# Inner layer of the graph blocks: four full passes of K, and the last 32 rows of four column groups side by side in TensorE's row groups

## The chip, the cores and the metric

The kernel runs on one core of a Trainium2 chip. The metric is device microseconds of one execution. All data are float32. TensorE (PE) runs each float32 matmul as two records in the trace, each with its own weight load; ScalarE is ACT, VectorE is DVE, GpSimd is POOL and SyncE is SP.

## The reference

6250 nodes with 256 features and 100000 edges with 96 features. Every node sums, maximizes and averages the features of the edges that point at it. A two-layer MLP works on the normalized node row, these three and a global row, which is the same for all nodes:

```python
h = jnp.concatenate([x, out1, out2, out3, u[batch]], axis=1)   # 256 + 96 + 96 + 96 (+ 64)
h = jax.nn.relu(h @ W1 + b1) @ W2 + b2                         # W1: 608 x 1024, W2: 1024 x 256
return h + x
```

out1 is the sum, out2 the maximum, out3 the mean. The result is added to x, normalized, and goes through a mixture of 16 experts (two per node, 256 to 512 to 256) and a last norm.

## The kernel before

VectorE scans the edges, sorted by target, in ten chunks from the last to the first (L1117 running sums, L1121 running maxima); SP stores each chunk's scans to DRAM and loads the next edges. That fills the time up to about 600 us.

Beside it run 25 steps of 250 nodes (`MACROS`, two tiles of `NT` = 125), from the last nodes to the first. In step i:

- POOL gathers (`gather`, L513 to L515) six tiles of scanned rows by index two steps ahead, then runs `add_rows` (L542: x1 = MLP output + residual), `residual`, `cut` (L520, which waits for the gathered rows of step i + 1), `norm1`, `join` (L524 to L528) and `norm2` (L547 to L552, which waits for the moments of x1 from ACT).
- PE runs `layer1` (L948 for the 256 node features, L950 for the three times 96 edge features): for each of eight groups of 128 hidden columns five matmuls into one of two PSUM banks, 3 and 4, by turns. Between them stands `router` of step i - 2 (L977). Then `turn` (L937, L939) transposes the rows of step i + 1, and `layer2` (L960) multiplies the eight ReLU tiles by W2 in two halves with `turn_x2` (L970) of step i - 1 between.
- ACT runs a fixed list, `gnn_step`: a ReLU behind each column group (L759, `relu`) and between them the moments of the next rows (L727, L732, `moments1`), `carry_in` (L710 to L718, which waits for the gathered rows and for L520), the store of x1 (L787), the moments of x1 (`moments2`, L768, L773), the masked neighbour rows (`mask_rows`, L742, L743, L746), the copies of the transposed rows (`take_turned`, L751 to L753) and of layer 2's output (`take_g`, L807).

Each engine's order is its program order; semaphores connect them. `h_psum` counts finished column groups, `h_ready` finished ReLUs, `turned` and `turned_out` the transposes and their copies, `g_psum` and `g_out` layer 2 and its copy. A ReLU frees the PSUM bank for the second next group.

After the steps come the routing (from about 790 us), 113 tiles of expert rows (about 880 to 1325 us; L1023, L1036 and L1044 on PE), and the final norm, in which PE alternates L1064 (K = 125, 512 columns) with L1066 (K = 1, two times 256 columns).

Of the kernel before, what the change touches and what calls it, by code (L numbers as in the profile page):

```python
# [87 lines left out]
def gnn_moe_kernel(nc, x, dst, edge_attr, u, gW1, gb1, gW2, gb2, gate_w, gate_b,  # L88
# [37 lines left out]
    HID_U = D + 3 * EF  # L126
    LINKS = [(lo, min(lo + 512, SLOTS)) for lo in range(0, SLOTS, 512)]
# [24 lines left out]
    with ExitStack() as ctx:  # L152
# [65 lines left out]
        W1a = a.take(3, HID, parts=EF)  # L218
# [13 lines left out]
        NB = [a.take(2, 3, EF, parts=NT) for _ in range(2)]  # L232
        XT = [a.take(DC, M) for _ in range(2)]
        AT = [a.take(3, M, parts=EF) for _ in range(2)]
# [128 lines left out]
        def _(sp):  # L363
# [12 lines left out]
            weight(W1a, gW1[D:D + 3 * EF, :].rearrange("(s f) h -> f s h", f=EF))  # L376
# [268 lines left out]
        def _(act):  # L645
# [103 lines left out]
            def take_turned(i, g, b):  # L749
                act.wait_ge(turned, i + 3)  # L750
                act.activation(XT[b], bank(0, 0, DC * M).rearrange("p (c n) -> p c n", c=DC), ACT.Identity)  # L751
                act.activation(AT[b][:, 0:2, :], bank(1, 0, 2 * M, EF).rearrange("p (s n) -> p s n", s=2), ACT.Identity)
                act.activation(AT[b][:, 2, :], bank(2, 0, M, EF), ACT.Identity).then_inc(turned_out, 1)  # L753

            def relu(i, g, hc):
                act.wait_ge(h_psum, i * HC + hc + 1)
                if hc == 0:
                    act.wait_ge(g_psum, i + 1)
                act.activation(H[:, hc, :], bank(3 + hc % 2, 0, M), ACT.Relu, bias=cbias[:, hc:hc + 1]).then_inc(h_ready, 1)  # L759
# [50 lines left out]
            def gnn_step(i, g, b):  # L810
# [3 lines left out]
                for hc in range(HC):  # L814
                    if more and hc in (1, 2):
                        moments1(*after(i, g, b), hc - 1)
                    if logit and hc == 2:
                        take_logits(i - 2)
                    if more and hc == 3:
                        carry_in(*after(i, g, b))  # L820
                    if norm and hc == 4:
                        store_x1(i - 1)
                    if norm and hc in (4, 5):
                        moments2(i - 1, hc - 4)
                    if more and hc == 6:
                        mask_rows(*after(i, g, b))
                    relu(i, g, hc)
                    if hc == 4 and (not isinstance(i, int) or i + 2 < MACROS):
                        act.wait_ge(residual_ready, 2 * i + 2)
                        load_x(i + 2, b)  # L830
# [76 lines left out]
        def _(pe):  # L907
            for sm, n in ((turned, 2), (turned_out, 1), (h_ready, 2), (g_psum, 1), (g_out, 1), (logits, 1), (x2_out, 1), (logits_out, 1),
# [21 lines left out]
            pe.wait_ge(ld_w, 8 * 16)  # L930

            def turn(i, g, b):
                pe.wait_ge(node_rows, i + 1)
                pe.wait_ge(turned_out, i + 1)
                for a in range(2):
                    for c in range(DC):
                        pe.transpose(bank(0, c * M + a * NT, c * M + (a + 1) * NT), XN[b][:, a, c * P:(c + 1) * P], ident[0:NT, 0:NT])  # L937
                    for s in range(3):
                        ins = pe.transpose(bank(1 + s // 2, s % 2 * M + a * NT, s % 2 * M + (a + 1) * NT, EF), NB[b][:, a, s, :], ident[0:NT, 0:NT])  # L939
                ins.then_inc(turned, 1)  # L940

            def layer1(i, g, b, between=None):
                pe.wait_ge(turned_out, i + 2)
                for hc in range(HC):
                    pe.wait_ge(h_ready, i * HC + hc + 1)
                    h = bank(3 + hc % 2, 0, M)
                    for c in range(DC):
                        pe.matmul(h, W1x[:, c, hc * P:(hc + 1) * P], XT[b][:, c, :], start=(c == 0), stop=False)  # L948
# [438 lines left out]
```

## Time and profile before

| | us |
|---|---|
| median of 3 runs (lowest to highest) | 1429.95 (1425.39 to 1429.99) |
| profiled execution | 1436.05 |
| its span | 1434.3 |
| PE busy in the span | 1237.5 (86%) |
| ACT busy | 643.3 (45%) |
| POOL busy | 797.7 (56%) |
| DVE busy | 844.1 (59%) |

The page's chain of waits is followed back from the last instruction; its shares are of the span. A timeline row has start, duration and, in brackets, how long the engine stood idle before it and who ended that. A row with a count merges instructions that follow each other without a gap. PE's busy time and the ends of its rows are modelled, so the distance between starts is the better measure of a matmul.

### The profile page before, as it was taken

What the parts mean: (1) busy time and instruction counts of PE and PEld (TensorE: products, weight loads), DVE (VectorE), ACT (ScalarE), POOL (GpSimd) and SP (SyncE); (2) the same over time, 40 slices, a digit from 0 to 9 for tenths busy, and PEclk for the clock granted to TensorE, in tenths of its full rate; (3) what the DMA queues carried; (4) which work ended last, traced back from release to release, by engine and by line L of the source; (5) the groups of instructions that cost most, each with busy time, mean ns of one, the idle gap of its engine ahead of it and who ended that gap; (6) DMA issues with size and microseconds to landing.
All of it is one profiled execution on the core that took longest, in us unless ns stands there. A gap on an engine that the chain in (4) does not pass through costs nothing.

```text
span 1434.3 us, 28757 instructions
## 1 busy us (share of the span) xinstructions
PE 1237.5 (86%) x6677; PEld 1070.2 (75%) x6678; DVE 844.1 (59%) x3007; ACT 643.3 (45%) x1919; POOL 797.7 (56%) x1060
## 2 busy tenths in 40 slices
PE   2006999999999999999999244999999999999899
PEld 1005888888888788888888233999999999998343
DVE  5989997998998998000000496343444344443786
ACT  5854556556566466566563100232323232332554
POOL 5775655656665565665651000667766776765122
PEclk7557999999999999999999668999999999999555
DMA  9976677777776746511110642222222222222883
GB/s 312 281 231 257 242 257 271 268 258 270 268 264 266 240 150 269 167 42 42 50 41 22 223 144 89 96 69 69 69 73 66 69 70 73 69 69 59 294 285 102
DMA packets 87180, 231.48 MB, mean 161 GB/s; under 512 B 22081, under 2 KB 34499, under 8 KB 86997
## 3 DMA queue, kind: packets, MB, share of 16 engines
q1 hardware_dynamic: 50113, 167.53, 32.6%
q0 software_dynamic: 26048, 43.47, 10.5%
q10 hardware_dynamic: 10964, 19.96, 4.1%
q14 instruction: 47, 0.39, 0.1%
q8 instruction: 8, 0.13, 0.0%
HBM read 116.42 MB, written 114.25 MB: 161 GB/s over the span
## 4 chain that ended last, share of the span: by engine, by line
PE 74%; DMA 7%; DVE 5%; issue 4%; POOL 4%; ACT 4%; POOLq 1%; DVEq 1%; ACTq 0%; SPq 0%; another core or an unknown queue 0%
PE ps L950 14%; PE ps L1036 14%; PE ps L1044 13%; PE ps L948 10%; PE ps L960 10%; DMA mem<-piece_carry,mem 4%; PE ps L1064 3%; PE ps L1066 3%; DMA mem<-in_dst_dram,mem 2%; PE ps L1023 2%; ACT mem L664 2%; DVE mem L1258 1%; PE ps L977 1%; POOL mem L513 1%; POOL mem L496 1%
## 5 line engine op out<-in xcount | busy, mean ns | idle before, releaser
L868 ACT ACTIVATE mem<-ps,mem 128x128 f32<-128x128 f32 x452 | 129.2, 368 | 375.6 <-PE ps L1036 369.6
L950 PE MATMUL ps<-mem 96*128 96x250 f32 x1200 | 290.0, 377 | 0.0
L950 PEld LDWEIGHTS ps<-mem 96*128 96x128 f32 x1200 | 229.3, 191 | 27.9
L1036 PEld LDWEIGHTS ps<-mem 128*128 128x128 f32 x1808 | 221.7, 194 | 6.7 <-DVE mem L1279 1.1
L1036 PE MATMUL ps<-mem 128*128 128x128 f32 x1808 | 222.5, 277 | 0.3 <-DVE mem L1279 0.3
L948 PE MATMUL ps<-mem 128*128 128x250 f32 x800 | 207.0, 381 | 8.7 <-ACT mem L759 7.3
L1044 PE MATMUL ps<-mem 128*128 x904 | 213.8, 379 | 0.5 <-issue 0.5
L1117 DVE TENSOR_TENSOR_SCAN mem<-ps,mem 128x80 f32<-128x80 f32 x960 | 208.0, 306 | 0.3
L1121 DVE TENSOR_TENSOR_SCAN mem<-ps,mem 128x80 f32<-128x80 f32 x960 | 207.8, 314 | 0.0
L614 POOL DMA_INDIRECT expert_rows<-mem x113 | 138.2, 1223 | 113.6 <-issue 93.2
L960 PE MATMUL ps<-mem 128*125 128x256 f32 x800 | 180.9, 379 | 0.6 <-ACT mem L759 0.6
L1044 PEld LDWEIGHTS ps<-mem 128*128 128x128 f32 x904 | 163.0, 190 | 18.3 <-issue 0.7
L948 PEld LDWEIGHTS ps<-mem 128*128 128x128 f32 x800 | 151.5, 192 | 28.4 <-ACT mem L759 9.2
L960 PEld LDWEIGHTS ps<-mem 128*125 128x125 f32 x800 | 146.1, 188 | 20.9 <-ACT mem L759 1.0
L759 ACT ACTIVATE mem<-ps,mem 128x250 f32<-128x250 f32 x200 | 93.1, 466 | 130.0 <-PE ps L950 120.7
L1292 DVE TENSOR_TENSOR mem<-ps,mem 128x256 f32<-128x256 f32 x113 | 48.0, 425 | 169.1 <-PE ps L1044 163.3
L1207 DVE TENSOR_TENSOR mem<-mem 125x800 f32<-125x800 f32 x1 | 1.0, 992 | 225.1 <-ACT mem L800 225.1
L1285 DVE COPY mem<-mem 128x1024 f32 x113 | 78.5, 694 | 85.0 <-issue 81.0
L608 POOL DMA_INDIRECT mem<-x_normed,mem x113 | 113.8, 1007 | 24.1 <-issue 16.1
L937 PE MATMUL ps<-mem 125*128 125x125 f32 x100 | 19.4, 276 | 91.5 <-ACT mem L746 91.5
L513 POOL DMA_INDIRECT mem<-run_max,mem x50 | 63.4, 1267 | 47.3 <-issue 45.9
L937 PEld LDWEIGHTS ps<-mem 125*128 125x128 f32 x100 | 13.4, 144 | 93.8 <-issue 91.5
(203 smaller groups left out, 1709.6 us busy)
## 6 DMA issues: line engine op xcount, KB each, us to landing
run_sum<-mem SPq DMA_DIRECT2D x40, 960.0 KB
run_max<-mem SPq DMA_DIRECT2D x40, 960.0 KB
mem<-in_edge_attr_dram SPq DMA_DIRECT2D x36, 960.0 KB
mem<-in_L_ffn_w_dram SPq DMA_DIRECT2D x32, 512.0 KB
mem<-expert_rows SPq DMA_DIRECT2D x22, 512.0 KB, 5.6
x_rows<-mem ACTq DMA_DIRECT2D x25, 256.0 KB, 2.0
x_normed<-mem ACTq DMA_DIRECT2D x25, 256.0 KB
mem<-in_x_dram ACTq DMA_DIRECT2D x24, 256.0 KB
```

Source lines behind the costliest of these rows:

```text
L608: pool.indirect_dma_start(out=XG[b], out_offset=None, in_=x2_d, in_offset=bass.IndirectOffsetOnAxis(slot_now[b], 0)).then_inc(xg_got[b], 16)
L614: pool.indirect_dma_start(out=ya_d, out_offset=bass.IndirectOffsetOnAxis(into_now[b], 0), in_=YO[b], in_offset=None).then_inc(yo_stored[b] ...
L759: act.activation(H[:, hc, :], bank(3 + hc % 2, 0, M), ACT.Relu, bias=cbias[:, hc:hc + 1]).then_inc(h_ready, 1)
L868: ins = act.activation(hT[b][:, c, :], bank(2 + b, c * P, (c + 1) * P), ACT.Relu, bias=eb1c[:, bass.ds(e, 1), c])
L948: pe.matmul(h, W1x[:, c, hc * P:(hc + 1) * P], XT[b][:, c, :], start=(c == 0), stop=False)
L950: ins = pe.matmul(h, W1a[:, s, hc * P:(hc + 1) * P], AT[b][:, s, :], start=False, stop=(s == 2))
L960: ins = pe.matmul(bank(5, a * D, (a + 1) * D, NT), H[:, hc, a * NT:(a + 1) * NT], W2[:, hc, :], start=(hc == 0), stop=(hc == HC - 1))
L1036: ins = pe.matmul(bank(2 + b, f * P, (f + 1) * P), w1now[b][:, c, f * P:(f + 1) * P], XgT[b][:, c, :], start=(c == 0), stop=(c == DC - 1))
L1044: ins = pe.matmul(bank(6 + b, 0, D), hT[b][:, c, :], w(c * D, D), start=(c == 0), stop=(c == FC - 1))
L1117: ins = dve.tensor_tensor_scan(out=Sb[:, ::-1, f], data0=keep[b][:, ::-1], data1=Eb[b][:, ::-1, f], initial=0.0, op0=ALU.mult, op1=ALU.add)
L1121: ins = dve.tensor_tensor_scan(out=Eb[b][:, ::-1, f], data0=bound[b][:, ::-1], data1=Eb[b][:, ::-1, f], initial=-FMAX, op0=ALU.min, op1=AL ...
L1285: dve.tensor_copy(w1now[b].rearrange("p c f -> p (c f)"), wexp[:, bass.ds(e, 1), 0:DC * FF].rearrange("p o w -> p (o w)")).then_inc(w1_sta ...
```

## The change

K of layer 1 is 256 + 288 = 544 = 4 × 128 + 32. The three 96-row blocks of neighbour features are now laid end to end: two full blocks of 128, and a rest of 32. The weights of the rest (`W1r`) are stored for four column groups in the four 32-partition strips, and the 32 features of the rest are written four times side by side (`NB`), so that the transposed tile `AT[:, 2]` holds them in each strip. A column group takes four full matmuls into its own bank; after four groups come their four rests, each from its own strip. Eight column groups are two such quads. The banks are 2, 3, 4, 5 and then 5, 2, 3, 4; bank 5 is also layer 2's. The third transposed block moves to bank 6, which the logits and x2 use, so `turn` waits for old logits and `turn_x2` for the copies. ACT's ReLUs come as two runs of four, and its other work is regrouped around them.

```diff
+    REST = 3 * EF - 2 * P
+    QUAD = P // REST
+    H_BANKS = ((2, 3, 4, 5), (5, 2, 3, 4))
+    RELUS = ((3, 0, 1, 2), (4, 5, 6, 7))
...
-            weight(W1a, gW1[D:D + 3 * EF, :].rearrange("(s f) h -> f s h", f=EF))
+            weight(W1a, gW1[D:D + 2 * P, :].rearrange("(s f) h -> f s h", f=P))
+            for n in range(QUAD):
+                weight(W1r[REST * n:REST * (n + 1)], gW1[D + 2 * P:HID_U, :].rearrange("r (q n h) -> n r q h", n=QUAD, h=P)[n])
...
-                    act.activation(NB[b][:, a, 0:2, :], RAW[b][:, a, :, :], ACT.Identity, scale=has[:, j])
-                    act.activation(NB[b][:, a, 2, :], RAW[b][:, a, 0, :], ACT.Identity, scale=rch[:, j])
+                    act.activation(NB[b][:, a, 0:2 * EF], RAW[b][:, a, :, :].rearrange("p s f -> p (s f)"), ACT.Identity, scale=has[:, j])
+                    act.activation(NB[b][:, a, 2 * EF:2 * P], RAW[b][:, a, 0, 0:EF - REST], ACT.Identity, scale=rch[:, j])
+                    act.activation(NB[b][:, a, 2 * P:3 * P].rearrange("p (n r) -> p n r", n=QUAD), spread(RAW[b][:, a, 0, EF - REST:EF], 1, QUAD),
+                                   ACT.Identity, scale=rch[:, j])
...
+            def relu(i, q):
+                act.wait_ge(h_psum, i * HC + (q + 1) * QUAD)
+                if q == 0:
                     act.wait_ge(g_psum, i + 1)
-                act.activation(H[:, hc, :], bank(3 + hc % 2, 0, M), ACT.Relu, bias=cbias[:, hc:hc + 1]).then_inc(h_ready, 1)
+                for hc in RELUS[q]:
+                    act.activation(H[:, hc, :], bank(H_BANKS[q][hc - q * QUAD], 0, M), ACT.Relu, bias=cbias[:, hc:hc + 1]).then_inc(h_ready, 1)
...
+                if norm:
+                    store_x1(i - 1)
+                if more:
+                    moments1(*after(i, g, b), 0)
+                    moments1(*after(i, g, b), 1)
+                    carry_in(*after(i, g, b))
+                relu(i, 0)
+                if logit:
+                    take_logits(i - 2)
+                if norm:
+                    moments2(i - 1, 0)
+                    moments2(i - 1, 1)
...
+                if more:
+                    mask_rows(*after(i, g, b))
+                relu(i, 1)
...
             def turn(i, g, b):
                 pe.wait_ge(node_rows, i + 1)
                 pe.wait_ge(turned_out, i + 1)
+                if not isinstance(i, int) or i >= 3:
+                    pe.wait_ge(logits_out, i - 1)
...
+                for q in range(HC // QUAD):
+                    for n in range(QUAD):
+                        hc = q * QUAD + n
+                        h = bank(H_BANKS[q][n], 0, M)
+                        if q:
+                            pe.wait_ge(h_ready, (i + 1) * HC + n + 1)
+                        elif n < QUAD - 1:
+                            pe.wait_ge(h_ready, i * HC + QUAD + n + 2)
+                        else:
+                            pe.wait_ge(g_out, i + 1)
+                        for c in range(DC):
+                            pe.matmul(h, W1x[:, c, hc * P:(hc + 1) * P], XT[b][:, c, :], start=(c == 0), stop=False)
+                        for s in range(2):
+                            pe.matmul(h, W1a[:, s, hc * P:(hc + 1) * P], AT[b][:, s, :], start=False, stop=False)
+                    for n in range(QUAD):
+                        pe.matmul(bank(H_BANKS[q][n], 0, M), W1r[REST * n:REST * (n + 1), q, :], AT[b][REST * n:REST * (n + 1), 2, :],
+                                  start=False, stop=True).then_inc(h_psum, 1)
+                    if between and q == 0:
+                        between()
...
                 for a in range(2):
                     for hc in range(HC):
+                        if a == 0 and (hc == 0 or hc > QUAD):
+                            pe.wait_ge(h_ready, (i + 1) * HC + max(hc, QUAD) + 1)
...
             def turn_x2(r):
                 pe.wait_ge(x2_rows, r + 1)
                 pe.wait_ge(logits_out, r + 1)
+                if not isinstance(r, int) or r + 2 < MACROS:
+                    pe.wait_ge(turned_out, r + 4)
```

On PE, the place around the router in the steps' loop read before (L948 and L950 layer 1, L977 router):

```order
L948 MATMUL ps<-mem 128x250 [waits h_ready]
L948 MATMUL ps<-mem 128x250
L950 MATMUL ps<-mem 128x250 x3
L977 MATMUL ps<-mem 125x16 [waits x2_turned_out]
L977 MATMUL ps<-mem 125x16 x3
L945 REGISTER_ALU
L948 MATMUL ps<-mem 128x250 [waits h_ready]
```

There the router followed the second of eight groups. Now it stands behind the first quad (L969 and L971 are the full passes, L973 the rests, L1002 the router):

```order
L969 MATMUL ps<-mem 128x250 [waits g_out]
L969 MATMUL ps<-mem 128x250
L971 MATMUL ps<-mem 128x250 x2
L973 MATMUL ps<-mem 128x250 x4
L1002 MATMUL ps<-mem 125x16 [waits x2_turned_out]
L1002 MATMUL ps<-mem 125x16 x3
L963 ISA
L969 MATMUL ps<-mem 128x250 [waits h_ready]
```

The fifth group behind it waits for the first ReLU of the quad, and that ReLU for all four rests. On ACT, the end of the carry block and what followed it (L716 and L718 carry, L759 ReLU, L787 store of x1, L768 moments of x1):

```order
L716 ACTIVATE mem<-mem 125x192 [waits pick_step]
L717 REGISTER_ALU
L718 ACTIVATE mem<-mem 125x192 [waits pick_step]
L756 REGISTER_ALU
L759 ACTIVATE mem<-ps,mem 128x250 [waits h_psum]
L787 REGISTER_ALU [waits x1_ready]
L787 ISA
L787 DMA x1_rows<-mem 128x512
L768 ACTIVATE mem<-mem 125x256 [waits norm2_rstd_ready,x1_ready]
```

The ReLU there was the fourth of the step; three stood ahead of the block. Now (L723 and L725 carry, L769 ReLU, L810 logits, L778 moments of x1):

```order
L723 ACTIVATE mem<-mem 125x192 [waits pick_step]
L724 REGISTER_ALU
L725 ACTIVATE mem<-mem 125x192 [waits pick_step]
L765 ISA
L769 ACTIVATE mem<-ps,mem 128x250 [waits g_psum,h_psum]
L769 ACTIVATE mem<-ps,mem 128x250 x3
L810 REGISTER_ALU [waits logits]
L810 ISA
L810 ACTIVATE mem<-ps 125x32
L778 ACTIVATE mem<-mem 125x256 [waits norm2_rstd_ready,x1_ready]
```

The carry block stands ahead of the first ReLU, the store of x1 ahead of both, at the step's start.

## Rows read from the trace of the kernel before

**Rows 1.** The page's chain of waits, share of the span by line
```profile
PE ps L950 14%; PE ps L1036 14%; PE ps L1044 13%; PE ps L948 10%; PE ps L960 10%; DMA mem<-piece_carry,mem 4%; PE ps L1064 3%; PE ps L1066 3%; DMA mem<-in_dst_dram,mem 2%; PE ps L1023 2%; ACT mem L664 2%; DVE mem L1258 1%; PE ps L977 1%; POOL mem L513 1%; POOL mem L496 1%
```

**Rows 2.** Timeline of PE in one step: start, duration, engine, line, operation, count
```profile
606.75 1.01 PE L948 MATMUL ps<-mem 128*128 128x250 f32 x4
...
610.98 0.95 PE L977 MATMUL ps<-mem 128*125 128x16 f32 x8
611.77 1.09 PE L948 MATMUL ps<-mem 128*128 128x250 f32 x4
...
624.55 0.38 PE L937 MATMUL ps<-mem 125*128 125x125 f32 x2
...
625.62 3.62 PE L960 MATMUL ps<-mem 128*125 128x256 f32 x16
...
632.96 1.01 PE L948 MATMUL ps<-mem 128*128 128x250 f32 x4
```

**Rows 3.** Timeline of ACT in the same step
```profile
609.14 0.47 ACT L759 ACTIVATE mem<-ps,mem 128x250 f32<-128x250 f32 x1 [1.43 <-PE ps L950]
609.51 0.41 ACT L727 ACTIVATE mem<-mem 125x256 f32<-125x256 f32 x1
...
612.58 0.19 ACT L732 ACTIVATION_READ_ACCUMULATOR mem<-mem 125x1 f32 x1
...
621.23 0.36 ACT L743 ACTIVATE mem<-mem 125x96 f32<-125x96 f32 x1
```

**Rows 4.** Timeline of POOL in the same step
```profile
612.28 0.60 POOL L520 TENSOR_TENSOR mem<-mem 125x192 f32<-125x192 f32 x1
...
620.57 0.19 POOL L547 TENSOR_SCALAR mem<-mem 125x2 f32<-125x2 f32 x1 [1.55 <-ACT mem L773]
...
634.24 1.28 POOL L542 TENSOR_TENSOR mem<-mem 125x512 f32<-125x512 f32 x1
```

**Rows 5.** Stretches: length, busy of PE, PEld, DVE, ACT, POOL, PEclk, DMA, GB/s
```profile
23.00:27.00 4.00, 4.00 (x18) 3.97 (x18) 4.00 (x20) 3.97 (x11) 3.13 (x3) 0.50 1.05 327
487.00:488.00 1.00, 1.00 (x4) 0.76 (x4) 1.00 (x6) 0.80 (x3) 0.40 (x1) 0.50 0.28 43
607.00:624.00 17.00, 17.00 (x86) 15.30 (x85) 0.00 (x0) 12.20 (x38) 10.08 (x16) 1.00 0.13 39
1344.00:1348.00 4.00, 4.00 (x8) 1.63 (x6) 3.74 (x13) 3.19 (x7) 1.27 (x1) 0.50 0.99 333
```

**Rows 6.** Timeline at two late landings: step starts (L948), L520, ReLU, PE
```profile
364.35 1.01 PE L948 MATMUL ps<-mem 128*128 128x250 f32 x4
...
373.89 0.60 POOL L520 TENSOR_TENSOR mem<-mem 125x192 f32<-125x192 f32 x1 [4.23 <-DMA mem<-piece_carry,mem]
...
391.40 0.80 PE L948 MATMUL ps<-mem 128*128 128x250 f32 x3
...
470.53 0.80 PE L948 MATMUL ps<-mem 128*128 128x250 f32 x3
...
482.71 0.59 POOL L520 TENSOR_TENSOR mem<-mem 125x192 f32<-125x192 f32 x1 [6.70 <-DMA mem<-piece_carry,mem]
...
484.86 0.45 ACT L759 ACTIVATE mem<-ps,mem 128x250 f32<-128x250 f32 x1
...
485.36 0.90 PE L948 MATMUL ps<-mem 128*128 128x250 f32 x3 [3.21 <-ACT mem L759]
...
501.89 0.80 PE L948 MATMUL ps<-mem 128*128 128x250 f32 x3
```

**Rows 7.** Timeline of PE in the final stage
```profile
1342.84 2.04 PE L1064 MATMUL ps<-mem 125*125 125x512 f32 x2 [5.73 <-DVE mem L1347]
1344.81 2.07 PE L1066 MATMUL ps<-mem 1*125 1x256 f32 x4
1346.81 2.07 PE L1064 MATMUL ps<-mem 125*125 125x512 f32 x2
```

**Rows 8.** Timeline of PE in the setup: matmuls of one column
```profile
23.52 3.57 PE L925 MATMUL ps<-mem 64*128 64x1 f32 x16
```

More of the change, by code:

```diff
@@ L217, in gnn_moe_kernel @@
         W1x = a.take(DC, HID)
-        W1a = a.take(3, HID, parts=EF)
+        W1a = a.take(2, HID)
+        W1r = a.take(2, P)
         W2 = a.take(HC, D)
@@ L231, in gnn_moe_kernel @@
         RAW = [a.take(2, 2, EF, parts=NT) for _ in range(2)]
-        NB = [a.take(2, 3, EF, parts=NT) for _ in range(2)]
+        NB = [a.take(2, 3 * P, parts=NT) for _ in range(2)]
         XT = [a.take(DC, M) for _ in range(2)]
-        AT = [a.take(3, M, parts=EF) for _ in range(2)]
+        AT = [a.take(3, M) for _ in range(2)]
         H = a.take(HC, M)
@@ L813, in gnn_step @@
                 logit = not isinstance(i, int) or i >= 2
[L814 to L830, printed above, removed]
+                if norm:
[10 more added lines that the diff above has]
+                    moments2(i - 1, 1)
+                if not isinstance(i, int) or i + 2 < MACROS:
+                    act.wait_ge(residual_ready, 2 * i + 2)
+                    load_x(i + 2, b)
+                if more:
+                    mask_rows(*after(i, g, b))
+                relu(i, 1)
                 if more:
@@ L907, in _ @@
         def _(pe):
-            for sm, n in ((turned, 2), (turned_out, 1), (h_ready, 2), (g_psum, 1), (g_out, 1), (logits, 1), (x2_out, 1), (logits_out, 1),
+            for sm, n in ((turned, 2), (turned_out, 1), (h_ready, HC), (g_psum, 1), (g_out, 1), (logits, 1), (x2_out, 1), (logits_out, 1),
                           (hot_used, 2), (x2_turned, 1), (xt_psum, 2), (xt_ready, 2), (h2_ready, 2), (y_psum, 2), (y_ready, 2)):
@@ L943, in layer1 @@
                 pe.wait_ge(turned_out, i + 2)
[L944 to L948, printed above, removed]
-                    for s in range(3):
-                        ins = pe.matmul(h, W1a[:, s, hc * P:(hc + 1) * P], AT[b][:, s, :], start=False, stop=(s == 2))
-                    ins.then_inc(h_psum, 1)
-                    if between and hc == 1:
+                for q in range(HC // QUAD):
[16 more added lines that the diff above has]
+                    if between and q == 0:
                         between()
             def layer2(i, g, b, between=None):
-                pe.wait_ge(h_ready, i * HC + HC + 2)
-                pe.wait_ge(g_out, i + 1)
                 for a in range(2):
                     for hc in range(HC):
+                        if a == 0 and (hc == 0 or hc > QUAD):
+                            pe.wait_ge(h_ready, (i + 1) * HC + max(hc, QUAD) + 1)
                         ins = pe.matmul(bank(5, a * D, (a + 1) * D, NT), H[:, hc, a * NT:(a + 1) * NT], W2[:, hc, :], start=(hc == 0), stop=(hc == HC - 1))
```

12 lines of the change are left out of this document (5 added, 7 removed).

## The prediction

> **What bounds the kernel now.** I read the page's chain of waits first: matmul lines lead it, and L950 (14%), L948 (10%) and L960 (10%) are the two layers of the graph blocks [rows 1]. The stage is 25 steps of 250 nodes. So next comes the PE timeline of one undisturbed step [rows 2]. It runs from 606.75 to 632.96, 26.21 us, without an idle note. Two column groups of layer 1, 20 matmul records, take 610.98 − 606.75 = 4.23, so a record takes 0.2115 us and layer 1 takes 80 of them, 16.92 us. The router takes 0.79, the ten transposes 1.07, layer 2 with the turn of x2 7.34. ScalarE and GpSimd both have idle notes in the same step [rows 3, 4]. PE is the bound there at full granted clock [rows 5]. A shorter layer 1 shortens the step unless one of the others becomes late.
>
> The exception is a step whose gathered edge rows land late. GpSimd's L520 waits for them. I took all 25 starts of L520 against the step's first L948. They are normally 5 to 6.6 us into the step; in seven steps they are 11.7, 7.2, 9.5, 9.5, 9.2, 12.2 and 8.2 us in. Two of the seven are shown [rows 6]: at 9.54 the step takes 27.05 instead of 26.21, and at 12.18 it takes 31.36, with PE idle for 3.21 and then at half clock for a while [rows 5]. The steps so lengthened lost 4.6, 0.8, 0.8, 0.5 and 5.1, together 11.8 us.
>
> **Full passes.** Of 80 records 16 belong to the last 32 rows of K (2 for each of 8 column groups); 64 stay as full passes, 64 × 0.2115 = 13.54 us.
>
> **Rests.** Four groups of 32 rows, two records each, every group in its own row group of TensorE. Nothing in the trace runs two row groups at once. From above: one after another, 8 × 0.2115 = 1.69 a quad. From below: all at once, the two records of one group, 0.42. I take a value between. The program issues both records of a group before the next group's, and matmuls start in program order. The second record of a group needs the same rows as its first, so it starts when that ends; the next group's first can run beside it. That makes five record times, 1.06 a quad, 2.12 a step. It is also near what eight weight loads need one behind another: the router's eight records with 16 columns are hardly anything but loads and take 0.79 [rows 2].
>
> The Trainium skill ("TensorE: Matmul & The Clock Gate", Measured speedup vs the span model) gives 3.07 times for four tiles of K=32 and 512 columns; by it a quad would be 1.69 / 3.07 = 0.55, and the sum below 25 us lower before late rows take some back. No row here shows it.
>
> **Changes of the tile size.** The final stage alternates K=125 with K=1, which the program issues in a 32-row tile [rows 7]. Between changes 1024 matmul columns stream, each record two passes, 1.707 us at 1.2 GHz; the blocks take 1.97 to 2.00. So a change costs 0.27 to 0.29 at a granted clock of 0.50 [rows 5]: the next weights are not loaded ahead. Here there are four a step, at full clock. From above 0.29 each. From below: a load-bound record took 3.57 / 16 = 0.223 at clock 0.50 [rows 8] and 0.79 / 8 = 0.099 at 1.00, so if all of it scales alike 0.13. I take 0.16, near the lower end, since load and array share that clock: 0.64 a step.
>
> The Trainium skill ("TensorE: Matmul & The Clock Gate", LDWEIGHTS) has a load take as long as its columns at 1.2 GHz, whatever the array's clock. By that the load's part would not shrink, a change would stay near 0.29, and the sum would be 13 us higher, at no gain. The two load-bound rows, 0.223 against 0.099, speak against it.
>
> Layer 1 comes to 13.54 + 2.12 + 0.64 = 16.30, 0.62 less than now; over 25 steps **−15.5 us**.
>
> **The order on ScalarE.** Before, eight ReLUs each followed their column group and small work lay between. Now four come only after the first quad, and everything ahead of them must be done: the store of x1, both moment passes and the carry block. Counted from the step's start: GpSimd's gathers end 1.28 in (634.24 − 632.96) [rows 4]; its add is done at about 2.9, and ScalarE's store waits for that. The two moment passes took at most 3.26 with a ReLU between them (609.51 to 612.77) [rows 3], so they end by 6.2. GpSimd's L520 begins at 5.5 and frees the carry block, whose ReLU starts 2.15 after L520 (482.71 to 484.86) [rows 6]: 7.7. The quad ends at 32 × 0.2115 + 0.16 + 1.06 = 7.99, and the ReLU that PE needs starts some 0.3 later, as L759 at 609.14 after the group that ended at 608.86. So ScalarE is in time, by 0.5 us. The router and one change, 0.95 us, lie on PE behind the quad and cover this ReLU (0.47 and its signals). In steps 0 and 1 there is no router: +0.6 for step 1.
>
> The second half: the four last ReLUs follow at a spacing of 0.37 (609.14 to 609.51) [rows 3] beside the transposes (1.07) and layer 2's first five passes, which don't need the last three. The copies of transposed rows slip by some 0.4; what waits behind them, the turn of x2, stands in the middle of layer 2, eight passes later. The new wait of the transposes for the old logits is met some 5 us earlier. The two added mask copies (like L743, 0.36) lie on ScalarE's slack, but before the first transposes PE waits for ScalarE: +0.7 once. The four added weight loads go out on SP before the first chunk of edges is stored, and PE first needs them when that wait ends, so they cost nothing; on SP nothing that is waited for stands behind them in that time but the loads of small parameters, needed later still.
>
> **Late rows.** This is the price. The carry block used to stand before the fourth ReLU, and PE got past it to the sixth column group. Now it stands before the first one. PE resumes 2.65 after L520 (482.71 to 485.36) [rows 6], and after the new quad it could go on at 7.99 + 0.16 + 0.79 + 0.1 = 9.04. A step is lengthened when L520 starts later than 6.4 in; now it is only from about 8.7 (9.54 costs 0.84). Against that GpSimd issues sooner. Its chain starts at L547, 13.82 into the step, once ScalarE's moments of x1 are done; those (2.5 us, like the passes above without the ReLU) now end at 8.3 + 4 × 0.37 + 0.2 + 2.5, about 12.5, 1.2 sooner, while the step is 0.6 shorter: the gathers go out 0.6 to 0.7 sooner in the next step. With 0.7 taken off the seven, what exceeds 6.4 is 4.6, 0.1, 2.4, 2.4, 2.1, 5.1 and 1.1, together 17.8: **+6.0** over today's 11.8. Step 0, by the same list, starts L520 10.4 us in and has no router for cover; it would lose 4.2 instead of 2.8: +1.4.
>
> **The sum**: −15.5 + 0.6 + 0.7 + 6.0 + 1.4 = −6.8. The stages behind only move. The profiled execution took 1436.05; it would take 1429.3. It lies 6.1 above the median of the runs, 1429.95, so I forecast a median of 1423.
>
> **Rivals.**
> A. The forecast; with the change of tile size at 0.13 to 0.22 and late rows a few us either way it spans 1414 to 1432.
> B. Row groups overlap more fully. Quads at 0.42 save another 2 × 0.64 × 25 = 32 us, at 0.86 (eight loads) 10. A shorter step meets late rows earlier, by up to 1.9 us in six of the steps, which takes back up to 11. Middle: 1402. For it: nothing but the data rows keep the groups apart. Against: program order and the shared weight path. By the Trainium skill's 3.07 (named above) the time would lie in this case.
> C. The change doesn't do what it says: rests run one behind another. Then +0.63 × 50 = 32 us on the sum, of which later steps give back 8 by meeting fewer late rows: 1447. For it: no two records overlap anywhere in this trace. Against: they all used the same rows.
> D. Slower by late rows. Nine bursts of edge traffic pass while the steps run, and the carry block now stands ahead of all ReLUs. If each burst hits a step as the worst one did (5.15 us), nine cost 46 instead of 11.8, and the total is −15.5 + 2.7 + 34.6 = +22: 1452. It makes the kernel measurably slower once the nine lose over 3.5 us on average. For it: GpSimd's issue moves against the bursts when the step gets shorter. Against: all but two of the nine cost less than 1 us today.
>
> **How the numbers follow.** A 0.58, B 0.17, C 0.14, D 0.11. A measurement tells about 0.5%, 7 us, from nothing; A's middle lies on that border. Faster: half of A (0.28) and B, 0.45. Same: 0.28 of A and 0.02 of C, 0.30. Slower: 0.25. The range reaches to the middles of B and C, 1402 to 1449.
>
> **What would show it.** In an undisturbed step after 600 us: the step at 25.6 instead of 26.21; four rests from the first to the next full pass in about 1.06 + 0.32 (0.55 for B, 2.0 for C), with a start to start spacing near 0.2 between a group's two records and near 0 between a group's second and the next one's first. Before 600 us: ScalarE idle at the carry block and PE idle before the fifth column group in about seven steps, 18 us in all. I would be wrong on the order if ScalarE made PE wait there in steps whose rows are in time, and on the clock if its row showed less than 1.00 after 600 us.

## The result, and the profile after

The changed kernel takes 1422.08 us in the median of 19 runs (1413.34 to 1427.29), the kernel before 1425.74 in the median of 19 (1419.48 to 1433.55). The ratio over all runs is 0.9961 with an interval of 0.9943 to 0.998. The medians lie 3.7 us apart and the means 5.5, so the change is some 0.4% faster: clear of noise, and inside the 0.5% that the forecast called no change. The forecast was 1423. It came out close because errors of opposite sign met: a far larger gain in the matmuls, a far larger loss by late rows, and, last, how far a profiled execution lies above its median.

The profiled execution took 1423.21 us, 12.8 less than the profiled one of before. That one lay 10 above the median of its 19 runs and this one 1, so the two profiles differ by more than the kernels do. The page's counterpart of [rows 1] begins like this; L969 and L971 are the full passes of layer 1, L973 its rests, L983 layer 2:

```profile
span 1421.5 us, 28692 instructions
...
PE 1201.3 (85%) x6677; PEld 1015.0 (71%) x6678; DVE 848.0 (60%) x3007; ACT 645.1 (45%) x1969; POOL 795.2 (56%) x1060
...
PE 54%; DVE 33%; DMA 4%; issue 4%; POOL 2%; ACT 1%; DVEq 1%; SPq 0%; POOLq 0%; ACTq 0%
PE ps L1061 14%; PE ps L1069 14%; DVE mem L1142 12%; DVE mem L1146 12%; PE ps L983 5%; PE ps L969 5%; PE ps L971 5%; PE ps L1089 3%; PE ps L1091 3%; PE ps L1048 2%; DVE mem L1162 2%; DVE mem L1283 1%; DMA mem<-piece_carry,mem 1%; DMA mem<-in_edge_attr_dram 1%; DVE mem L1167 1%
...
L969 PE MATMUL ps<-mem 128*128 128x250 f32 x800 | 214.1, 391 | 27.2 <-ACT mem L769 25.7
```

Two things differ. The chain now runs through VectorE's scans (L1142, L1146) for a quarter of the span, where it ran through PE in the 25 steps: the rows that the gathers bring come from these scans. This share rests on one place. The chain passes from the steps to the scans at the gather that GpSimd issues at 465.48, which SP's signal that a chunk is stored released; below it stands the same gather of another step, with no such wait:

```profile
465.48 1.33 POOL L520 DMA_INDIRECT mem<-run_max,mem  x1 [1.61 <-SPq L408]
```

```profile
409.81 1.33 POOL L520 DMA_INDIRECT mem<-run_max,mem  x1 [1.47 <-issue]
```

The wait was worth 0.14 us, so the quarter of the span doesn't say that the scans limit the steps. And PE is idle 25.7 us before L969 on account of ScalarE's ReLU, L769; before, its first layer waited 7.3 for it. The steps come in two kinds.

An undisturbed step, PE's timeline of the changed kernel (start, duration, engine, line, operation, count; [rows 2] shows the same step of before):

```profile
606.54 1.01 PE L969 MATMUL ps<-mem 128*128 128x250 f32 x4
...
612.46 1.01 PE L971 MATMUL ps<-mem 128*128 128x250 f32 x4
613.39 0.70 PE L973 MATMUL ps<-mem 32*128 32x250 f32 x8
614.03 1.04 PE L1002 MATMUL ps<-mem 128*125 128x16 f32 x8
614.92 1.09 PE L969 MATMUL ps<-mem 128*128 128x250 f32 x4
...
621.86 0.70 PE L973 MATMUL ps<-mem 32*128 32x250 f32 x8
622.49 0.43 PE L950 MATMUL ps<-mem 125*128 125x125 f32 x2
...
623.62 3.62 PE L983 MATMUL ps<-mem 128*125 128x256 f32 x16
...
630.96 0.80 PE L969 MATMUL ps<-mem 128*128 128x250 f32 x3
```

The step takes 630.96 − 606.54 = 24.42 instead of 26.21: 1.79 less, where 0.62 was forecast. The eight records of the rests start at 613.39 and the router starts at 614.03, 0.64 later.

A step with late rows, whose counterpart is in [rows 6]; first PE's timeline:

```profile
417.43 1.01 PE L969 MATMUL ps<-mem 128*128 128x250 f32 x4
...
424.92 1.04 PE L1002 MATMUL ps<-mem 128*125 128x16 f32 x8
430.21 2.03 PE L969 MATMUL ps<-mem 128*128 128x250 f32 x4 [4.25 <-ACT mem L769]
432.04 1.87 PE L971 MATMUL ps<-mem 128*128 128x250 f32 x4
```

ScalarE's timeline in the same step, from the last of its moments to the ReLUs:

```profile
422.94 0.19 ACT L739 ACTIVATION_READ_ACCUMULATOR mem<-mem 125x1 f32 x1
427.63 0.64 ACT L717 ACTIVATE mem<-mem 125x96 f32<-125x96 f32 x2 [4.51 <-DMA mem<-piece_carry,mem]
...
429.71 1.53 ACT L769 ACTIVATE mem<-ps,mem 128x250 f32<-128x250 f32 x4
```

GpSimd's last gather ahead of it, and its wait for the gathered rows (L527 is the L520 of before):

```profile
417.50 1.21 POOL L522 DMA_INDIRECT mem<-piece_carry,mem  x1 [0.30 <-issue]
...
427.56 0.59 POOL L527 TENSOR_TENSOR mem<-mem 125x192 f32<-125x192 f32 x1 [4.99 <-DMA mem<-piece_carry,mem]
```

And stretches of it: length, busy time of PE, PEld, DVE, ACT and POOL, granted clock, DMA share and GB/s, as in [rows 5]:

```profile
424.00:425.00 1.00, 1.00 (x11) 0.40 (x9) 1.00 (x7) 0.00 (x0) 0.00 (x0) 1.00 1.04 361
428.00:429.00 1.00, 0.00 (x0) 0.00 (x0) 1.00 (x6) 0.97 (x5) 0.83 (x3) 0.89 0.11 46
430.00:436.00 6.00, 5.79 (x15) 4.79 (x16) 6.00 (x30) 5.04 (x19) 3.25 (x7) 0.53 0.74 301
```

The gathers are issued no later than in other steps: the last one ends 1.28 us in, in step 19 1.08. But the gathered rows land 10.13 us into the step (427.56 − 417.43). ScalarE, done with its moments, stands at the carry block, L717, with all ReLUs behind it. PE finishes the router and has nothing left for 4.25 us. It resumes 2.65 after L527, and then works at the lower of its two clock levels (0.53 of full speed) until about 436. The step lasts 31.47: 7.05 too long, of which 4.25 is idle and 2.8 the clock. While the gather is out, the DMA engines move 361 GB/s in the stretch shown, most of it SP's edge traffic.

All 25 steps, from such rows (start of L527 counted from the step's first L969):

| step | period | L527 in | PE idle before 5th group |
|---|---|---|---|
| 0 | 32.38 | 11.08 | 4.67 |
| 3 | 31.37 | 10.73 | 4.86 |
| 7 | 31.41 | 9.67 | 3.79 |
| 9 | 25.37 | 6.66 | 0.79 |
| 11 | 31.47 | 10.13 | 4.25 |
| 13 | 30.39 | 9.30 | 3.42 |
| 17 | 28.21 | 7.83 | 1.95 |
| 10, 15, 16 | 24.95 to 25.16 | 5.58 to 5.80 | 0.37 to 0.58 |
| the others | 24.26 to 24.47 | 4.69 to 5.28 | 0 to 0.67 |

In the late steps from step 3 on, idle is L527's start less 5.88: 10.13 − 4.25, 9.67 − 3.79, 6.66 − 0.79; in step 0, which has no router, less 6.41. The first 24 steps take 627.49 us: 24 × 24.42 = 586.1 and 41.4 of excess, 25.7 of it idle time of PE and 15.7 lower clock. Before, they took 641.71: 24 × 26.21 = 629.0 and 12.7 of excess. So 43 us were gained and 28.7 given back, 14.2 net. The steps begin 3.2 later than before, the last step gives its 1.8: 12.8 in all, the difference of the two profiled executions. Between the medians, 3.7 apart, more was given back than in this pair, since a usual execution of before has less excess than the profiled one.

### The profile page after: what moved, and what is told of

Read it like the earlier page. It is cut to its first block, busy times and chain, and to the rows that moved or that the text cites. A ratio compares the mean times of both kernels' runs of the same rounds, so it can differ in the third digit from the quotient of the medians.

```text
span 1421.5 us, 28692 instructions
## 1 busy us (share of the span) xinstructions
PE 1201.3 (85%) x6677; PEld 1015.0 (71%) x6678; DVE 848.0 (60%) x3007; ACT 645.1 (45%) x1969; POOL 795.2 (56%) x1060
## 4 chain that ended last, share of the span: by engine, by line
PE 54%; DVE 33%; DMA 4%; issue 4%; POOL 2%; ACT 1%; DVEq 1%; SPq 0%; POOLq 0%; ACTq 0%
PE ps L1061 14%; PE ps L1069 14%; DVE mem L1142 12%; DVE mem L1146 12%; PE ps L983 5%; PE ps L969 5%; PE ps L971 5%; PE ps L1089 3%; PE ps L1091 3%; PE ps L1048 2%; DVE mem L1162 2%; DVE mem L1283 1%; DMA mem<-piece_carry,mem 1%; DMA mem<-in_edge_attr_dram 1%; DVE mem L1167 1%
## 5 line engine op out<-in xcount | busy, mean ns | idle before, releaser
L969 PE MATMUL ps<-mem 128*128 128x250 f32 x800 | 214.1, 391 | 27.2 <-ACT mem L769 25.7
L1061 PEld LDWEIGHTS ps<-mem 128*128 128x128 f32 x1808 | 221.8, 194 | 5.7
L1142 DVE TENSOR_TENSOR_SCAN mem<-ps,mem 128x80 f32<-128x80 f32 x960 | 207.9, 303 | 0.3
L971 PE MATMUL ps<-mem 128*128 128x250 f32 x800 | 208.1, 383 | 0.0
L1146 DVE TENSOR_TENSOR_SCAN mem<-ps,mem 128x80 f32<-128x80 f32 x960 | 207.8, 308 | 0.0
L969 PEld LDWEIGHTS ps<-mem 128*128 128x128 f32 x800 | 156.2, 198 | 47.5 <-ACT mem L769 27.4
L983 PE MATMUL ps<-mem 128*125 128x256 f32 x800 | 180.9, 379 | 0.7 <-ACT mem L769 0.7
L1069 PEld LDWEIGHTS ps<-mem 128*128 128x128 f32 x904 | 163.0, 190 | 18.3 <-issue 0.7
L971 PEld LDWEIGHTS ps<-mem 128*128 128x128 f32 x800 | 156.8, 196 | 19.8
L983 PEld LDWEIGHTS ps<-mem 128*125 128x125 f32 x800 | 146.2, 188 | 21.0 <-ACT mem L769 1.1
L950 PE MATMUL ps<-mem 125*128 125x125 f32 x100 | 20.7, 289 | 94.4 <-ACT mem L755 94.4
L769 ACT ACTIVATE mem<-ps,mem 128x250 f32<-128x250 f32 x200 | 77.0, 467 | 49.9 <-PE ps L973 49.8
L520 POOL DMA_INDIRECT mem<-run_max,mem x50 | 63.3, 1265 | 47.3 <-issue 43.6
L950 PEld LDWEIGHTS ps<-mem 125*128 125x128 f32 x100 | 11.5, 144 | 102.2 <-issue 102.2
```

The costliest lines, as they stand in the source:

```text
L769: act.activation(H[:, hc, :], bank(H_BANKS[q][hc - q * QUAD], 0, M), ACT.Relu, bias=cbias[:, hc:hc + 1]).then_inc(h_ready, 1)
L971: pe.matmul(h, W1a[:, s, hc * P:(hc + 1) * P], AT[b][:, s, :], start=False, stop=False)
L983: ins = pe.matmul(bank(5, a * D, (a + 1) * D, NT), H[:, hc, a * NT:(a + 1) * NT], W2[:, hc, :], start=(hc == 0), stop=(hc == HC - 1))
L1061: ins = pe.matmul(bank(2 + b, f * P, (f + 1) * P), w1now[b][:, c, f * P:(f + 1) * P], XgT[b][:, c, :], start=(c == 0), stop=(c == DC - 1))
L1069: ins = pe.matmul(bank(6 + b, 0, D), hT[b][:, c, :], w(c * D, D), start=(c == 0), stop=(c == FC - 1))
L1142: ins = dve.tensor_tensor_scan(out=Sb[:, ::-1, f], data0=keep[b][:, ::-1], data1=Eb[b][:, ::-1, f], initial=0.0, op0=ALU.mult, op1=ALU.add)
```

## The experiments

**The rests one behind another.** Do the row groups really run side by side? All rests take their rows from the same 32, so six of the eight column groups get the rest of another group's weights (not seven, as the expectation has it: the first group of each quad keeps its own); the instructions are the same in number and size.

```diff
-W1r[REST * n:REST * (n + 1), q, :], AT[b][REST * n:REST * (n + 1), 2, :],
+W1r[0:REST, q, :], AT[b][0:REST, 2, :],
```

> All eight rests of a step read the weights and features of the first 32-partition strip, so that no two of them are in different row groups; the values for seven of the eight column groups are then those of the wrong weights, all counts, sizes and orders are as in the changed kernel. Theory A (the four row groups run at once): without it a quad takes 8 records of 0.2115 plus the two changes of tile size, about 2.0 us from the end of the last full pass to the next pass, against 0.73 in the changed kernel; an undisturbed step takes 24.42 + 2 x 1.27 = 26.96 us, and the kernel is some 15 to 35 us slower than before (26.96 against 26.21 a step, plus late gathers). Rival (a record of a 32-row tile is short by itself, whether or not others run beside it): the quad stays at 0.73 and the step at 24.4, the time like the changed kernel's.

Measured: 1457.96 us (4 runs, 1449.58 to 1460.84), ratio to the kernel before 1.0185, 1.0123 to 1.0247. PE's timeline of this kernel:

```profile
621.62 1.01 PE L971 MATMUL ps<-mem 128*128 128x250 f32 x4
622.56 1.95 PE L973 MATMUL ps<-mem 32*128 32x250 f32 x8
624.44 1.04 PE L1002 MATMUL ps<-mem 128*125 128x16 f32 x8
```

Here eight records and the way out take 1.88 (624.44 − 622.56). Eight at 0.2115 are 1.69, so 0.19 comes on top; ahead of the first record it is 622.56 − (621.62 + 4 × 0.2115) = 0.09. The 0.28 in all is what the two changes of tile size cost. Of the 0.19, 0.1 lies between the first record of the rests and the second, which start 0.315 apart where later ones start 0.21 apart, and 0.09 ahead of the router. With four row groups the same stretch took 0.64, and less 0.19 that is 0.45: about the two records of one group, 0.42. The changed kernel's trace says so record by record. These are the records at work in its quad at 613.50 to 613.60 and at 613.90 to 613.95:

```profile
613.39 0.49 PE L973 MATMUL ps<-mem 32*128 32x250 f32 x4
```

```profile
613.71 0.39 PE L973 MATMUL ps<-mem 32*128 32x250 f32 x4
```

The first records of all four groups start within 0.02 us, and the four second ones 0.315 later, again within 0.02. All four groups run at once, first and second records alike. The step with all rests in one row group measures 26.90, and 2 × 1.24 = 2.48 is its distance to 24.42. This settles the rests: without the row groups the change is a loss of some 31 us (1.8%) against the kernel before.

**Smaller edge loads.** Which traffic makes the gathers late? The loads of edges that go out while the steps run move a twentieth of their bytes, so the sums over edges are those of old data. Once on the changed kernel, once on the one before.

```diff
-            def load_edges(b, lo, first=0):
+            def load_edges(b, lo, first=0, part=1):
+                    t1 = t0 + (t1 - t0) // part
```

> The changed kernel with the loads of the edges of chunks 2 to 9 cut to a twentieth of their rows (same number of DMAs; the rest of the edge data is left out, so sums and maxima are of stale rows). Theory A (the gain of 1.8 us a step is given back where a gather lands in the burst of edge loads, because the carry block stands ahead of the quad's ReLUs): the five or six steps of 28 to 31.5 us fall to about 24.4 to 26, and the kernel is 25 to 35 us faster than before. Rival (the late landings come from the stores of the scans, or from the gathers' own length): the long steps stay and the time is within 6 us of the changed kernel's.

> The same cut of the edge loads in the kernel before. Theory A: its two long steps (30.85 and 31.36) and three of 26.7 to 27.05 fall to 26.2, so it gains about 8 to 12 us; the difference between this and the changed kernel with the same cut is then 24 x 1.8 = 43 us less the rest of the late steps, 30 to 43 us. Rival (the changed kernel's own late steps have another cause than the loads): the difference between the two stays near the 5 us measured.

Measured: 1416.18 (6 runs, 1414.93 to 1418.52; ratio 0.9913, 0.9877 to 0.9949) and 1424.69 (10 runs; 0.9985, 0.9958 to 1.0012). I had expected far more: 25 to 35 us of the first against the kernel before, and 8 to 12 of the second, whose gain is within noise. The first's long steps moved rather than went: steps 10, 12 and 14 now take 30.25 to 30.39, with L528 (the same instruction) 8.8 to 9.3 in and PE idle for 3 to 3.4, and step 0 takes 32.69. The 24 steps take 619.83, only 8 less. In the kernel before, with the same loads, step 0 takes 26.94, one step with L521 at 9.55 takes 27.15, and no other is longer than 26.3, though L521 starts up to 8.74 us in. So two things follow. The edge loads alone are not what delays the gathers; the stores of the scans' results use the same engines, but were not cut by themselves. And a landing 8.74 in is free before (26.26), while one 8.82 in costs the changed kernel 5.8 us (30.25): its shorter first quad and the earlier place of the carry block make the excess.

**Smaller pieces of edge traffic.** The loads and stores move the same bytes, but each chunk's in 8, 16 or 40 transfers instead of 4: packets of 3840, 1920 or 768 bytes for 7680. A gather's small packets would then stand behind shorter ones.

```diff
-    CUTS = [(n * T // 4, (n + 1) * T // 4) for n in range(4)]
+    CUTS = [(n * T // 8, (n + 1) * T // 8) for n in range(8)]
```

> The changed kernel with edges and scans moved in eight pieces of ten rows a partition (3840 B each) in place of four of twenty (7680 B); the bytes are the same. If a gather's packets wait in turn behind one large packet each (theory B on why they land late), smaller packets let them through up to twice as fast: late landings come 2 to 4 us sooner and the kernel gains 8 to 20 us on the changed kernel. If the gathers are late because the engines' total work ahead of them is the same, or because more packets cost more, nothing or a loss of up to 10 us.

> The kernel before with edges and scans moved in eight pieces of half the size. Theory A (smaller packets let the gathers through; the kernel before has only some 12 us of lateness to lose): 5 to 12 us faster than before, so that the changed kernel with the same pieces (1402.6) stays 12 to 20 us ahead. Rival (the smaller pieces help by something else, as the scans' own speed, that both kernels share): as much faster as the changed kernel was by them, 19 us.

> The changed kernel with sixteen pieces of five rows (1920 B a packet). If the packet that a gather's packet waits for is what counts, its late landings shrink again, from the 24 us over the undisturbed steps that eight pieces leave to some 12 to 18, and the kernel takes 1390 to 1398 us. If the cost of more packets or more issues on SP outweighs that, 1402 to 1420.

> The kernel before with sixteen pieces of 1920 B a packet. With eight pieces each of its steps already took 26.21 us, so theory A (what is left to gain by smaller packets is lateness, and this kernel has none left) gives 1418 to 1423, as with eight pieces (1421.2), and a distance of 25 to 30 us to the changed kernel with sixteen (1394.5), where 24 x 1.8 = 43 us of shorter layers less its late steps stand. Rival (sixteen pieces speed up something both kernels share): another 8 us faster, 1413 or less.

> The changed kernel with forty pieces of two rows (768 B a packet). Late landings have 8.5 us left over 24 steps with sixteen pieces. If smaller packets still help, 1388 to 1393 us; but SP issues one in 0.5 to 0.75 us, forty in 20 to 30 us a burst and three bursts a chunk of 54 us, so I expect SP or the packets' overhead to hold up the scans: 1395 to 1500 us, VectorE idle between chunks.

| pieces | kernel | median us (range, runs) | ratio to before, interval | 24 steps | PE idle for L769 (L759 of before) |
|---|---|---|---|---|---|
| 4 | changed | 1422.08 (1413.34 to 1427.29, 19) | 0.9961, 0.9943 to 0.998 | 627.49 | 25.7 |
| 8 | changed | 1402.58 (1398.14 to 1404.53, 4) | 0.9802, 0.9751 to 0.9853 | 609.64 | 12.9 |
| 16 | changed | 1394.5 (1386.55 to 1397.88, 5) | 0.9774, 0.9729 to 0.982 | 594.57 | 7.5 |
| 40 | changed | 1391.56 (1390.52 to 1395.32, 4) | 0.9739, 0.967 to 0.9808 | 588.04 | 1.3 |
| 4 | before | 1425.74 (1419.48 to 1433.55, 19) | 1 | 641.71 | 7.3 |
| 8 | before | 1421.2 (1418.78 to 1422.7, 10) | 0.9946, 0.9925 to 0.9967 | 629.42 | 0 |
| 16 | before | 1420.49 (1418.81 to 1422.95, 10) | 0.9949, 0.9919 to 0.9978 | 628.78 | 0 |

The group of full passes in the pages of the changed kernel with 40 pieces, to be read against its row with 4 above:

```profile
L969 PE MATMUL ps<-mem 128*128 128x250 f32 x800 | 205.6, 379 | 2.8 <-ACT mem L762 1.4 <-ACT mem L769 1.3
```

These runs show where the gain had gone. With 16 pieces both ways the change is worth 25 to 26 us, not 4 to 5.5. With 40 all steps but the first take 24.3 to 24.6, and the 24 steps are 40.7 shorter than before's with 16: nearly the 43 that shorter steps alone make. The total gains only 29 on that, as this kernel's steps begin at 131.74 instead of 119.97: VectorE is busy for only 76.33 of the first 120 us, against 95.81, and waits for its many small transfers. In its page SP is on the chain, where it hardly was:

```profile
PE 82%; SPq 7%; DVE 5%; issue 2%; DMA 2%; ACT 1%; POOL 1%; DVEq 1%; POOLq 0%; ACTq 0%
```

I had given 1388 to 1393 us if smaller packets still helped, and expected rather that SP or their overhead would hold up the scans, 1395 to 1500. SP is on the chain, and the total is faster all the same. In the steps the chain passes through PE again, so the scans had not bounded them. The best kernel here, 1391.56, is 2.6% faster than the one before. The kernel before gains 0.5% by smaller pieces and varies less with them (4 us between its runs instead of 14); its steps had little excess to give back.

Another reading is that smaller transfers, issued one by one, thin the traffic out, and that this lets the gathers through. For 8 and 16 pieces the traces speak against it. Of the 460 stretches of 1 us from 140 to 600, the DMA share is over 0.9 in 236 with 4 pieces, 263 with 8 and 269 with 16, and 389, 372 and 357 GB/s are moved in these: the engines are as full as before, and yet the rows land earlier. With 40 pieces it is over 0.9 in only 90, at 298 GB/s, so there thinner traffic can have part in it. That a gather's packet waits behind one large packet at a time is the likely reason; no run shows it packet by packet.

The time lost to the lower clock fell faster still than the idle time. With 8 pieces the excess of 24 steps is 23.6 us, of which 12.9 idle; with 16 it is 8.5, of which 7.4 idle. Two gaps of the same length, the first in the kernel with 8 pieces, the second in the one with 16; each with PE's first records behind the gap and a stretch as in [rows 5]:

```profile
358.98 2.03 PE L969 MATMUL ps<-mem 128*128 128x250 f32 x4 [2.56 <-ACT mem L769]
```

```profile
359.00:364.00 5.00, 5.00 (x12) 4.13 (x13) 5.00 (x25) 4.04 (x15) 2.83 (x6) 0.50 0.67 216
```

```profile
479.27 1.11 PE L969 MATMUL ps<-mem 128*128 128x250 f32 x4 [2.55 <-ACT mem L769]
```

```profile
479.30:485.00 5.70, 5.70 (x27) 5.13 (x28) 5.70 (x28) 4.67 (x18) 3.01 (x7) 1.00 0.19 42
```

Behind 2.56 us of idle the granted clock is 0.50 and the step takes 30.03, 3.05 more than idle and usual step together. Behind 2.55 us it is 1.00 and the step takes 27.14, 0.17 more. A third step, with 8 pieces, fell to the lower clock after only 0.79 us of idle and took 27.06. So the length of the gap alone doesn't set the price.

**The carry block behind the first ReLUs.** The other half of the reading of the 28.7 us: not only when rows land but where the carry block stands.

```diff
                     moments1(*after(i, g, b), 1)
-                    carry_in(*after(i, g, b))
                 relu(i, 0)
+                if more:
+                    carry_in(*after(i, g, b))
```

> The changed kernel with the carry block moved on ScalarE from ahead of the first quad's four ReLUs to right behind them; nothing else. Theory A (late gathers cost what they do because this block stands ahead of those ReLUs): no step has PE idle before its fifth column group any more, and the long steps of 28 to 31.5 us fall to about 25 to 28. The price: the carry block ends at about 11 us in the step instead of 7.5, the mask rows 2 us later, and PE waits for them before its transposes, so an undisturbed step takes 25 to 26.5 us instead of 24.42. In all 24 steps about 605 to 635 us instead of 627, the kernel between 10 us faster and 8 slower than the changed one. Rival (the long steps come from the length of the gathers, wherever the block stands): steps of 30 us and more stay, PE waiting for them at another place, and the kernel is 10 to 30 us slower than the changed one.

> Eight pieces and the carry block behind the first quad's ReLUs together. With few late landings left the price of the order is paid in every step for little: 24 steps of 25 to 26.5 us against 610 in all with eight pieces alone, so 0 to 25 us slower than the 1402.6 of eight pieces alone. It would be faster only if the undisturbed step stays under 24.9.

Measured: 1426.65 (10 runs, 1424.59 to 1432.24; 1.0001, 0.9969 to 1.0032), and with 8 pieces 1410.85 (6 runs, 1405.99 to 1421.15; 0.9858, 0.9811 to 0.9905). PE no longer stops before the fifth column group, but it stops before the transposes, in each step. This is its timeline in a step whose rows are in time:

```profile
619.49 0.70 PE L974 MATMUL ps<-mem 32*128 32x250 f32 x8
621.46 0.43 PE L951 MATMUL ps<-mem 125*128 125x125 f32 x2 [1.27 <-ACT mem L755]
```

The mask rows that the transposes read (L755) come late by 1.27, since ScalarE's moments of x1 and all behind them slipped by the carry block. A usual step costs 25.75 instead of 24.42, which is 32 us over 24 steps; a late one costs 29.0 to 29.96 instead of 30.4 to 31.5. Together 631.97 against 627.49. With 8 pieces it loses 8 us to the kernel with its carry block ahead. Neither of these two places is free: ahead, the block passes late rows on to PE; behind, it delays what PE needs next. The place that the change gives it has the better median both times, though the intervals touch; places between the ReLUs were not tried.

## Why the forecast came out, step by step

**The number.** The sum of the terms, −6.8, put the profiled execution at 1429.3. It took 1423.21, 12.8 less than before's, so the sum was 6 us short. The forecast then took off 6.1 us for the distance of a profiled execution to its median, as three runs of before had it. Here the profiled execution lies 1.1 above its median. That 5 us of error made up for most of the 6, so how near 1423 came to 1422.08 was luck. Against the median of before the forecast was 7 us less, and 3.7 came. The terms follow.

**Full passes, 64 × 0.2115.** Right: the first 32 records run from 606.54 to 613.31 (612.46 + 4 × 0.2115).

**Rests, 1.06 a quad.** Wrong: 0.45. The step that failed is "the second record of a group needs the same rows as its first, so it starts when that ends; the next group's first can run beside it", to which I added program order. The four groups' first records start together, and so do their second ones. The second record of group 0 does not hold up group 1. This was the mechanism of rival B at its lower bound, to which I gave 0.17. The Trainium skill ("TensorE: Matmul & The Clock Gate", Measured speedup vs the span model) has 3.07 times for four tiles of 32 rows and 512 columns; the two kernels show 1.69 / 0.45 = 3.8 here at 250 columns. Its figure was nearer than the program-order reasoning I preferred. I had set a measured case aside for a mechanism that no row bore out.

**Change of tile size, 0.16 each.** Near: 0.28 for a pair, 0.14 each on average. At the lower clock level it had been 0.27 to 0.29 [rows 7], so it shrinks with the clock, as I took it to. Layer 1 thus costs 13.54 + 2 × 0.72 = 14.98, not 16.30, and gains 1.94 a step. The step shows 1.79; in the step shown the router takes 0.89 instead of 0.79 and the transposes 1.13 instead of 1.07. Over 24 steps that is 43 where I had 15.

**Late rows, +6.0, and +1.4 in step 0.** Wrong: +28.7. The places were right but for step 5, and so was the first half of the mechanism: the carry block ahead of all ReLUs, PE resuming 2.65 after L527. The threshold came to 5.88 instead of 6.4, since the quad is shorter. Even the idle time was nearly right: 17.8 and 4.2 for step 0 forecast, 22 together, and 25.7 measured, 2 of it in steps whose rows are in time. What failed is that I added those microseconds as if an idle microsecond cost one. Behind idle stretches of 2 to 5 us PE ran at half clock for a while (some 5.6 us in step 11), and this costs 1.8 to 3.3 more in each of six steps, 16 in all. It had stood in my own rows: step 13 of before lost 5.15 with 3.21 idle [rows 5, 6]. The extra idle and this half clock are 19 of the 21 us that I was short; the rest is that steps 0 and 1 of before lost less than I had put down. I saw the half clock and left it out of the price. The two gaps of 2.55 and 2.56 us above show that it could not have been priced by the length of the gap alone.

**The order on ScalarE in steps in time.** Right in most steps, missed in three. In the step shown the ReLUs start at 614.39, 0.36 behind the router's start, and PE doesn't wait. But the margin that I gave as 0.5 us is gone in steps 10, 15 and 16, where PE waits 0.4 to 0.6. L527 waits for no rows there. GpSimd's gathers end 1.6 to 2.0 into these steps instead of about 1.1; its L549 (x1) and with it ScalarE's moments follow later by as much, and the carry block and the ReLUs stand behind those. I had named such a wait as a sign of being wrong. The gathers do come earlier, but by 0.1 to 0.3 us in the last steps (GpSimd has issued them 1.07 into the step instead of 1.25 in step 19, 1.40 instead of 1.63 in step 22), not by 0.6 to 0.7. Its chain from the moments of x1 (L554, before L547) to the gathers starts 618.40 − 606.54 = 11.86 into the step shown instead of 13.82:

```profile
618.40 0.19 POOL L554 TENSOR_SCALAR mem<-mem 125x2 f32<-125x2 f32 x1 [1.49 <-ACT mem L783]
```

That is 1.96 sooner, where I had 1.2, but the step is 1.79 shorter and not 0.62, and only the difference, 0.17, reaches the next step's gathers. The second half of the step had no new wait.

**The start, +0.7.** It was 3.2. Most is the first gather's landing, seen in GpSimd's timeline of after and, below it, of before:

```profile
113.99 0.59 POOL L527 TENSOR_TENSOR mem<-mem 125x192 f32<-125x192 f32 x1 [6.82 <-DMA mem<-piece_carry,mem]
```

```profile
111.28 0.59 POOL L520 TENSOR_TENSOR mem<-mem 125x192 f32<-125x192 f32 x1 [3.59 <-DMA mem<-piece_carry,mem]
```

The added weight loads need not be the cause: the kernel with all rests in one row group has them too and begins its steps at 120.77, earlier than the 122.31 of before. Leaving 40 pieces aside, the profiled kernels with the change begin at 120.8 to 125.6 and those without it at 119.0 to 122.3, one execution each, so this term is not resolved.

**The rivals.** C fell: the rests do overlap. The kernel with all rests in one row group is C made real: its step is 26.90, near the 26.85 that C comes to, and its total lies 31 us above before where C had 17. D's mechanism happened for the most part: six steps lost 3.8 to 8 us each. With no more than the 15 us of gain that I had forecast it would have made the kernel slower; the surplus of the rests paid for it. Against before's 12.7, the excess came to 41.4, near D's 46. What B and D would each have done happened together. I had weighed them as alternatives. They are not: a shorter step is what runs into late rows, and I should have put the two in one case. The range's upper end, said to be the middle of C, is 1449 where C has 1447; nothing hangs on it.

Open: whether gathers issued one step sooner, or expert weights loaded more slowly around 575 us (step 17), would take the rest of the excess. Neither was tried.

## What to carry to other kernels

Rests of K of 32 rows are worth putting side by side even with fp32's two records each: four groups took 0.45 us, not 1.69, and getting in and out cost 0.28. When the step of a tuned loop gets shorter, list what arrives from outside on its own schedule, and count for each late arrival the idle time and the half clock that can follow it: none or 3 us behind the same 2.5 us of idle here. Where small gathers share the DMA engines with large transfers, cutting the large ones into smaller packets can be worth more than the change itself: here 4 to 5.5 us became 25 or 26. And before a forecast is moved from a profiled execution to a median, ask how far the two lie apart from one execution to the next.

## What the runs showed of the hardware

- Four fp32 matmuls of 32 rows and 250 columns in the four row groups, two records each and issued one group after another, took 0.45 us, against 1.69 in one row group.
- The first records of the four groups started within 0.02 us of each other, the four second ones 0.315 us later.
- Going from 128-row to 32-row tiles and back cost 0.28 us at full clock: 0.09 ahead of the first record, 0.1 behind it and 0.09 ahead of the next full-height one.
- Behind 2.56 us of idle on PE the granted clock was 0.50 for the next 5 us, behind 2.55 us it was 1.00.
- The clock also fell without any idle time on PE. In the kernel with all rests in one row group, some steps of 28.59 us instead of 26.90 showed this in the middle of a busy stretch (columns as in the stretches above):

```profile
622.00:625.00 3.00, 3.00 (x16) 2.18 (x16) 0.00 (x0) 2.05 (x7) 1.95 (x5) 1.00 0.00 0
625.00:629.00 4.00, 4.00 (x14) 3.33 (x14) 0.00 (x0) 3.29 (x13) 1.20 (x3) 0.57 0.00 0
```

  PE is busy throughout, and the granted clock is 0.57. Just before, from 622.56 to 625.33, PE had run the eight rests one behind another and the router with its 16 columns. Four of the 24 steps show this, though all run the same records. Apart from step 0 of before, the changed kernel and the one before have no such step. What sets it off stays open; it makes that kernel's total a bit worse than its rests alone do.
- With the same bytes moved, packets of 7680, 3840, 1920 and 768 bytes left an excess of 41, 24, 8.5 and 2 us in 24 steps of the changed kernel. With 7680, 3840 and 1920 bytes the DMA engines were over 0.9 busy in 236, 263 and 269 of 460 stretches of 1 us.
